# Message stage of a graph kernel: attributes turned into PSUM and masked there, messages three tiles to a bank

**Profiler page.** How to read it: one execution, slowest core, us unless ns; L and a number is a source line. 1 busy time by engine, 2 the same in 40 slices (tenths; PEclk the granted TensorE clock), 3 DMA queues, 4 the chain that set the end, 5 groups by cost and what they waited for, 6 DMA issues and landing times. The chain is left out here.

```text
span 4955.3 us, 109747 instructions
## 1 busy us (share of the span) xinstructions
PE 3725.4 (75%) x32221; PEld 2958.4 (60%) x32221; DVE 3997.7 (81%) x7155; ACT 1174.3 (24%) x3221; POOL 3124.9 (63%) x3256
## 2 busy tenths in 40 slices
PE   4777777778777777886999767777777777677775
PEld 3455555555555555666999655555555555555554
DVE  8999999999999999875888457777777777777775
ACT  1333333333333333330000411111111111111111
POOL 0577777777777777772000257777777777777774
PEclk8799888989898888987999878888888888888887
DMA  5344444444444444546999333333333333333332
GB/s 171 94 119 117 109 114 116 115 108 115 117 116 108 116 116 116 129 113 208 302 303 302 97 75 76 76 76 76 76 76 76 76 76 76 76 76 76 76 76 46
DMA packets 585275, 567.77 MB, mean 115 GB/s; under 512 B 180294, under 2 KB 473639, under 8 KB 584855
## 3 DMA queue, kind: packets, MB, share of 16 engines
q0 software_dynamic: 150528, 258.71, 19.5%
q1 hardware_dynamic: 401238, 230.91, 19.4%
q10 hardware_dynamic: 33408, 76.99, 4.8%
HBM read 407.78 MB, written 158.52 MB: 114 GB/s over the span
## 5 line engine op out<-in xcount | busy, mean ns | idle before, releaser
L1036 POOL DMA_INDIRECT messages<-stage,place x1568 | 1524.4, 972 | 593.5 <-issue 432.8
L2269 POOL DMA_INDIRECT q_fg<-f,q_index x1568 | 1533.0, 978 | 493.9 <-issue 460.0
L1338 PEld LDWEIGHTS ps_m<-by_attr,turned 128*128 128x128 f32 x6272 | 1016.2, 211 | 219.5 <-issue 138.9
L1338 PE MATMUL ps_m<-by_attr,turned 128*128 128x160 f32 x6272 | 1118.3, 336 | 9.3 <-DVE by_attr L1128 6.5
L2506 PE MATMUL q_ps_m<-q_prod,q_onehot_sh 128*32 128x160 f32 x12544 | 576.0, 330 | 545.3 <-DVE q_sums L2331 545.3
L2506 PEld LDWEIGHTS q_ps_m<-q_prod,q_onehot_sh 128*32 128x32 f32 x12544 | 397.4, 119 | 661.7 <-DVE q_sums L2331 559.9
L1247 ACT COPY stage<-ps_m 128x320 f32<-128x320 f32 x784 | 344.1, 440 | 1318.2 <-PE ps_m L1338 1313.8
L2331 DVE SCALAR_TENSOR_TENSOR q_sums<-q_ps_m,split_q,q_sums 128x161 f32 x784 | 301.2, 384 | 417.7 <-issue 345.1
L1128 DVE STREAM_TRANSPOSE by_attr<-by_node 128x2048 f32<-128x2048 f32 (+1 forms) x294 | 547.9, 1915 | 2.7 <-ACT by_node L1222 2.7
L1544 PE MATMUL ps_g<-rows_in,local 128*128 128x161 f32 x3328 | 459.1, 300 | 47.3 <-DVE local L1495 47.3
L1544 PEld LDWEIGHTS ps_g<-rows_in,local 128*128 128x128 f32 x3328 | 458.8, 190 | 47.9 <-DVE local L1495 47.9
(11 more groups left out here) (238 smaller groups left out, 3877.2 us busy)
## 6 DMA issues: line engine op xcount, KB each, us to landing
nat<-in_edge_attr SPq DMA_DIRECT2D x392, 256.0 KB
rows_in<-messages SPq DMA_DIRECT2D x208, 324.0 KB, 3.4
rows_in<-messages ACTq DMA_DIRECT2D x208, 324.0 KB, 3.5
messages<-stage,place POOLq DMA_INDIRECT x1568
q_fg<-f,q_index POOLq DMA_INDIRECT x1568
q_a<-in_edge_attr SPq DMA_DIRECT2D x196, 64.0 KB
messages<-zeros SPq DMA_DIRECT2D x25, 324.0 KB, 3.1
xw<-in_x SPq DMA_DIRECT2D x98, 80.0 KB
```

The source lines that it names most:

```text
L1036: nc.gpsimd.indirect_dma_start(out=msgs, out_offset=bass.IndirectOffsetOnAxis(ap=place[:, r, k:k + 1], axis=0), in_=stage[:, r, k, :], in_ ...
L1338: last = nc.tensor.matmul(ps_m[g % BANKS][:, k % 2 * D0:k % 2 * D0 + D0], turned[:, r, half, k * P:(k + 1) * P], by_attr[:, r, k, :, half] ...
L2269: nc.gpsimd.indirect_dma_start(out=fg[:, i, place_of(v), :], out_offset=None, in_=f_tab, in_offset=bass.IndirectOffsetOnAxis(ap=index[:, i ...
```

**Starting point.**

| what | before |
|---|---|
| median of 3 runs | 4956.37 us (4953.85 to 4958.17) |
| profiled execution, its own time | 4956.94 us |
| its span | 4955.3 us |
| VectorE (DVE) busy, whole span | 3997.7 us (81%) |
| TensorE (PE) busy | 3725.4 us (75%) |
| GpSimd (POOL) busy | 3124.9 us (63%) |
| ScalarE (ACT) busy | 1174.3 us (24%) |

**Task.**

```python
row, col = (edge_index[0], edge_index[1])
tp = fctp_messages(node_features[col], edge_attr_tensor, W1, W2, W3, W4)
messages = tp @ Wm + bm
agg = jax.ops.segment_sum(messages, row, num_segments=N_NODES)
upd = jnp.concatenate([node_features, agg], axis=-1) @ Wu + bu
return node_features + upd
```

```python
s1 = jnp.einsum('ea,eb,abc->ec', xs, es, W1) * (1.0 / np.sqrt(MUL0_N * MUL0_E))
s2 = jnp.einsum('eai,ebi,abc->ec', xv, ev, W2) * (1.0 / (np.sqrt(3.0) * np.sqrt(MUL1_N * MUL1_E)))
v1 = jnp.einsum('ea,ebi,abc->eci', xs, ev, W3) * (1.0 / np.sqrt(MUL0_N * MUL1_E))
v2 = jnp.einsum('eai,eb,abc->eci', xv, es, W4) * (1.0 / np.sqrt(MUL1_N * MUL0_E))
```

**Change tried.** Each edge's node number within its tile is written as bytes to DRAM in the prologue, and loaded for every epoch, broadcast to all partitions (`load_rel`); the 4-row form made by TensorE in the prologue is gone. `masks` turns the unmasked attributes once, four tiles at a time, into a PSUM bank (`nat_t`), and masks from there into both halves of `turned`. The four message banks of two tiles become three banks of three, three and two tiles, twice an epoch. The epoch's nodes are turned into the free columns of the third message bank, behind the second set of messages, and not into a bank of the node products. `step_b` and `step_c` become one step. `places` runs three deep, with two places for the running count. The `dst` numbers for the tables behind the stage get a tile of their own.

```diff
-            rel_t = sb("rel_t", [P, TILES, 4], mybir.dt.uint8)
+            rel_flat = nc.dram_tensor("edge_rel", (TILES * P,), mybir.dt.uint8, kind="Internal").ap()
+            rel_b = sb("rel_b", [P, 2, EP * P], mybir.dt.uint8)
...
+            def load_rel(sp, n, r):
+                of_epoch = rel_flat[bass.ds(n * EP * P, EP * P)].rearrange("(o b) -> o b", o=1)
+                sp.dma_start(rel_b[:, r, :], of_epoch.broadcast_to([P, EP * P])).then_inc(s_rel_b[r], 16)
...
+                        sp.wait_ge(s_rel8, 1)
+                        sp.dma_start(rel_flat[0:FULL * P * P].rearrange("(b p e) -> p b e", p=P, e=P), rel8[:, 0:FULL, :]).then_inc(s_rel_out, 16)
+                        sp.dma_start(rel_flat[FULL * P * P:].rearrange("(p e) -> p e", e=P), rel8[0:REST, FULL, :]).then_inc(s_rel_out, 16)
...
+                        act.wait_ge(s_rel, 3)
+                        nc.scalar.copy(rel8[:, :, :], rel[:, :, :]).then_inc(s_rel8, 1)
...
-                        for b in range(BLOCKS):
-                            act.wait_ge(s_rel_ps, b + 1)
-                            rows = P if b < FULL else REST
-                            nc.scalar.copy(rel_t[:, b * P:b * P + rows, :].rearrange("p t j -> p j t"), ps_rel[:, b % 2, :, 0:rows]).then_inc(s_rel_t, 1)
...
-                        for b in range(BLOCKS):
-                            rows = P if b < FULL else REST
-                            if b >= 2:
-                                pe.wait_ge(s_rel_t, b - 1)
-                            for j in range(4):
-                                for q in range(4):
-                                    last = nc.tensor.matmul(ps_rel[32 * q:32 * q + 32, b % 2, j, 0:rows], rel[0:rows, b, 32 * j:32 * j + 32], ident[0:rows, 0:rows],
-                                                            start=True, stop=True, tile_position=(0, 32 * q))
-                            last.then_inc(s_rel_ps, 1)
...
-                ps_m = [ps(f"ps_m{b}", [P, 512]) for b in range(4)]
+                ps_m = [ps(f"ps_m{b}", [P, 512]) for b in range(3)]
+                nat_t = ps("nat_t", [P, 4 * P])
...
+                ps_xt = ps_m[2][:, 2 * D0:2 * D0 + P]
+                ps_xz = [ps_m[2][32 * part:32 * part + 32, 2 * D0 + P:512] for part in range(2)]
+                TILES_OF = [slice(k, min(k + 3, half + 8)) for half in (0, 8) for k in range(half, half + 8, 3)]
+                SETS = len(TILES_OF)
+                CHUNKS0 = EP // 4
+                YEV = 13
...
                             def find(i):
-                                if i >= 2:
-                                    dve.wait_ge(s_took, t * UNITS + (i - 1))
+                                if i >= 3:
+                                    dve.wait_ge(s_took, t * UNITS + (i - 2))
                                 elif at is not None:
                                     dve.wait_ge(s_took, t * UNITS)
                                     dve.wait_ge(s_kept, t)
-                                nc.vector.tensor_scalar(eq[:, i % 2, :], bucket[:, cols], iota[:, bass.ds(key + i, 1)], None, ALU.is_equal).then_inc(s_eq, 1)
+                                nc.vector.tensor_scalar(eq[:, i % 3, :], bucket[:, cols], iota[:, bass.ds(key + i, 1)], None, ALU.is_equal).then_inc(s_eq, 1)
 
                             def count(i):
                                 dve.wait_ge(s_eq, t * UNITS + (i + 1))
+                                if i >= 2:
+                                    dve.wait_ge(s_took, t * UNITS + (i - 1))
+                                    dve.wait_ge(s_next, t * UNITS + (i - 1))
+                                elif at is not None:
+                                    dve.wait_ge(s_took, t * UNITS)
+                                    dve.wait_ge(s_next, t * UNITS)
+                                nc.vector.tensor_tensor_scan(ps_run[:, i % 2, :], ps_one.broadcast_to([P, SPANC]), eq[:, i % 3, :],
+                                                             next_place[:, bass.ds(key + i, 1)], ALU.mult, ALU.add).then_inc(s_run, 1)
+
+                            def take(i):
+                                dve.wait_ge(s_run, t * UNITS + (i + 1))
                                 if i:
                                     dve.wait_ge(s_took, t * UNITS + i)
-                                    dve.wait_ge(s_next, t * UNITS + i)
-                                elif at is not None:
-                                    dve.wait_ge(s_next, t * UNITS)
-                                nc.vector.tensor_tensor_scan(ps_run, ps_one.broadcast_to([P, SPANC]), eq[:, i % 2, :],
-                                                             next_place[:, bass.ds(key + i, 1)], ALU.mult, ALU.add).then_inc(s_run, 1)
-
-                            def take(i):
-                                dve.wait_ge(s_run, t * UNITS + (i + 1))
                                 dve.sem_inc(s_begun, 1)
-                                nc.vector.copy_predicated(found[:, :], bits[:, i % 2, :], ps_run).then_inc(s_took, 1)
-                                nc.vector.tensor_copy(next_place[:, bass.ds(key + i, 1)], ps_run[:, SPANC - 1:SPANC]).then_inc(s_next, 1)
+                                nc.vector.copy_predicated(found[:, :], bits[:, i % 3, :], ps_run[:, i % 2, :]).then_inc(s_took, 1)
+                                nc.vector.tensor_copy(next_place[:, bass.ds(key + i, 1)], ps_run[:, i % 2, SPANC - 1:SPANC]).then_inc(s_next, 1)
...
-                            if not first:
-                                dve.wait_ge(s_msg, n * PAIRS0)
-                            if not first:
-                                dve.wait_ge(s_mask, n * 2)
-                            nc.vector.tensor_copy(ps_rel, rel_t[:, bass.ds(n * EP, EP), :].rearrange("p t j -> p (t j)")).then_inc(s_at, 1)
-                            dve.wait_ge(s_at, n + 1)
-                            at = ps_rel.unsqueeze(2).broadcast_to([P, EP * 4, 32])
-                            for half in range(2):
-                                if not first or half:
-                                    dve.wait_ge(s_turn, n * 2 + half)
-                                nc.vector.scalar_tensor_tensor(masked[:, :, :], at, quarter[:, half:half + 1], nat[:, :, :].rearrange("p t (j w) -> p (t j) w", w=32),
-                                                               ALU.is_equal, ALU.mult).then_inc(s_mask, 1)
-                                dve.wait_ge(s_mask, n * 2 + (half + 1))
-                                nc.vector.transpose(turned[:, r, half, :], masked[:, :, :].rearrange("p t w -> p (t w)")).then_inc(s_turn, 1)
+                            for c in range(CHUNKS0):
+                                part = slice(c * 4 * P, c * 4 * P + 4 * P)
+                                if c or not first:
+                                    dve.wait_ge(s_mask, n * (2 * CHUNKS0) + 2 * c)
+                                nc.vector.transpose(nat_t[:, :], nat[:, 4 * c:4 * c + 4, :].rearrange("p t w -> p (t w)")).then_inc(s_nat_t, 1)
+                                if c == 0:
+                                    dve.wait_ge(s_rel_b[r], t * 16 + 16)
+                                    if not first:
+                                        dve.wait_ge(s_msg, n * SETS)
+                                dve.wait_ge(s_nat_t, n * CHUNKS0 + (c + 1))
+                                for half in range(2):
+                                    nc.vector.scalar_tensor_tensor(turned[:, r, half, part], rel_b[:, r, part], quarter[:, half:half + 1], nat_t[:, :],
+                                                                   ALU.is_equal, ALU.mult).then_inc(s_mask, 1)
...
+                        def message(n, r, g, ahead):
+                            act.wait_ge(s_msg, n * SETS + (SETS + g + 1))
+                            if g == 2 and ahead:
+                                turn_xt()
+                                turn_xz()
+                            tiles = TILES_OF[g]
+                            k = tiles.stop - tiles.start
+                            nc.scalar.copy(stage[:, r, tiles, 0:D0], ps_m[g % BANKS][:, 0:k * D0].rearrange("p (k c) -> p k c", k=k)).then_inc(s_mev, 1)
...
-                        def turn(t, r, first=False):
+                        def turn(t, r):
                             pe.wait_ge(s_xw[r], t * 16 + 16)
                             pe.wait_ge(s_sel, t * 2 + (r + 1))
-                            if not first:
-                                pe.wait_ge(s_ev, (t * 2 + r) * YEV - 4)
-                            nc.tensor.matmul(ps_y[2][:, 0:P], xw[:, r, 0:P], sel[:, r, :], start=True, stop=True)
-                            nc.tensor.matmul(ps_y[2][0:NV, P:2 * P], xw[:, r, P:D0], sel[:, r, :], start=True, stop=True).then_inc(s_xt_ps, 1)
+                            nc.tensor.matmul(ps_xt, xw[:, r, 0:P], sel[:, r, :], start=True, stop=True)
+                            for part in range(2):
```

(115 more changed lines are left out.)

87 lines of the change are left out of this document (39 added, 48 removed).

**Predicted.** VectorE was taken to bound the ranking epochs at 21.5 us, then GpSimd's scatters at 20.4 once VectorE fell to 19.9; some 84 epochs at 20.5 or 20.6 save 80 us, giving 4,878 us, range 4,854 to 4,925.

**Outcome.** Run time went down by 1.2%.

The changed kernel takes 4893.91 us (median of 6 runs, 4892.05 to 4897.11) against 4955.17 us before (6 runs, 4953.82 to 4958.17): the ratio is 0.9876, 95% interval 0.9863 to 0.9889, so it is 61 us faster.

What follows compares the result with a forecast made beforehand.

Steps and rivals of the forecast that it cites:

- The bound: Message stage: VectorE sets the pace at 21.5 us an epoch; after the change GpSimd's scatters do, at 20.4 us.
- The masks: VectorE, message stage: masking and turning the attributes falls from 9.6 us an epoch to near 8.7, 0.9 us less.
- the hand-overs: VectorE's masking in the message stage: eight hand-overs an epoch, some 0.15 us at each.
- The ranking: VectorE, message stage: three deep removes the 0.16 us wait ahead of each copy and more, some 0.7 us an epoch.
- TensorE's new order: TensorE, message stage: loses its wait for the node rows and stays under 20 us an epoch.
- ScalarE's turned copies: TensorE, message stage: pays about 1 us for the turned copies.
- 80 us for the stage: Message stage: total gain of 80 us, from the 84 epochs or so that rank.
- The epochs with ranking: Message stage: the 84 epochs or so that rank go from 21.5 us each to 20.5 or 20.6.
- The last 14 epochs: End of the message stage: already run near the scatter pace and gain little.
- The loads for the tables behind the stage: Behind the message stage: table loads start earlier, a few us.
- the case that was to speak against the gain: VectorE's small PSUM masks and transposes cost 3 us an epoch more, some 22.5 us; kernel 5,040 us; slower had chance 0.06.

**Why the prediction was right, and where its sum was off.**

**The main cause.** Before, VectorE set the pace of the message stage in the 84 of 98 epochs in which it also ranks, at 21.46 us an epoch. The change takes about 2 us an epoch from it (its own need, which is an epoch without its waits for other engines, fell from 21.3 us to 19.4), but only 0.77 us is gained, because GpSimd's scatters of the messages, 16 an epoch at one in 1.275 us, need about 20.65 us an epoch with their own gaps and were not faster in any run. With 1.29 us an epoch of other work added to GpSimd, the changed kernel took 129 us more, all of 98 x 1.29 = 126; the same addition cost the kernel before 64 us, and the two kernels, 61 us apart without it, then took 5023.11 and 5020.33 us. With the ranking put back to two deep, about 1 us of VectorE's work an epoch, the changed kernel stayed where it was (4894.46 us against 4893.91). The time between scatters beyond their steady spacing of 1.275 us, summed over the stage, fell from 95 us to 36 us; that difference of 59 us is the gain, within what runs differ by. Of the 36 us that are left, 32 lie in 13 long gaps that the scatters make at fixed numbers (below; three of them are longer than the rest, by 9 us together). With those gaps as they were, the stage runs within 4 us of what the scatters allow.

**The bound was named rightly.** The prediction said that VectorE leads, that GpSimd stands next at 20.4 us an epoch, and that GpSimd would take over; this is what the runs show, and not luck. The waits show the takeover: ScalarE waited 85.7 us in 400 until a buffer of `stage` had been scattered, and the waits of VectorE and TensorE stand behind that one.

**The masks: sum right, parts not.** The prediction had 9.6 us an epoch for masking and turning the attributes before and 8.7 after. The timeline of VectorE before, from the small copy to the turning of the node products:

```profile
1019.50 0.23 DVE L1113 CAST ps_at<-rel_t 128x64 f32 x1
...
1019.77 2.35 DVE L1119 SCALAR_TENSOR_TENSOR masked<-ps_at,quarter,nat 128x2048 f32<-128x2048 f32 x1
...
1022.15 2.31 DVE L1122 STREAM_TRANSPOSE turned<-masked 128x2048 f32<-128x2048 f32 x1
...
1029.12 5.59 DVE L1128 STREAM_TRANSPOSE by_attr<-by_node 128x2048 f32<-128x2048 f32 x3
```

is 1019.50 to 1029.12, 9.62 us; and after:

```profile
1005.62 0.72 DVE L1128 STREAM_TRANSPOSE nat_t<-nat 128x512 f32<-128x512 f32 x1
...
1006.37 1.41 DVE L1135 SCALAR_TENSOR_TENSOR turned<-rel_b,quarter,nat_t 128x512 f32<-128x512 uint8 x2
...
1007.81 0.73 DVE L1128 STREAM_TRANSPOSE nat_t<-nat 128x512 f32<-128x512 f32 x1
...
1008.57 1.40 DVE L1135 SCALAR_TENSOR_TENSOR turned<-rel_b,quarter,nat_t 128x512 f32<-128x512 uint8 x2
...
1014.30 5.62 DVE L1142 STREAM_TRANSPOSE by_attr<-by_node 128x2048 f32<-128x2048 f32 x3
```

1005.62 to 1014.30, 8.68 us. The parts were off both ways. A mask of 512 columns takes 744 ns, and a pair 1.41 us, so that the second starts 0.66 us after the first, where the prediction had 0.6; a turn takes 0.73, where it had 0.65; and the hand-overs that it put at 0.15 us each are 0.03. Smaller pieces cost more by their sum: 2,048 columns took 2,351 ns in one instruction and take 4 x 744 = 2,976 in four, 208 ns more for each instruction added. As the two of a pair overlap, VectorE is held less: 4 x 1.41 us against 2 x 2.35, 0.16 us for each of the six added. (The inputs differ too, so this is not a measure of a fixed cost alone.) The Trainium skill, page "VectorE: DVE Perf Modes", section on the TRN2 errata, gives a fixed cost and a cost by column for each instruction, and by it a 512-column instruction from PSUM to SBUF would be, as an estimate, (120 + 512) / 0.96 = 658 ns. This trace agrees in kind and has 744.

**The ranking: under-sized, and unpaid.** For the ranking three deep the prediction took 0.7 us an epoch, the 0.16 us wait ahead of each copy and some of the rest. Over the whole stage, the epochs that rank three buckets went from 4.9 us to 4.0 for it, and those with four from 6.6 to 5.4 (means of 41 each): 1.0 us on average. So VectorE's need fell to 19.4 us and not to the 19.9 of the prediction, and this changed nothing, since the scatters were already behind it. Put alone into the kernel before, the ranking gave 49 of the 61 us (4907.75 us), and without it the change gave all of them (4894.46). So the two parts do not add up: either one brings VectorE's need to 20.4 us, just under the scatters' 20.65, and the second buys time in which VectorE waits. With both, VectorE was busy 366 of 400 us, with the ranking put back 374.

**TensorE's new order: no gain was shown for it.** In the kernel before, TensorE waited 33.0 us in 200 ahead of the node turn, 18.7 of them for the selection by VectorE and 14.3 for the node rows (900 to 1,100 us):

```profile
L1304 PE MATMUL ps_y<-sel,xw 128*128 128x128 f32 x19 | 6.6, 437 | 33.0 <-DVE sel L1136 18.7 <-DMA xw<-in_x 14.3
```

With the turn behind the second set of messages that wait is gone, as predicted, and TensorE waits 37.1 us in 200 for ScalarE's turned copies instead. That is 3.8 us an epoch where the prediction had about 1; ScalarE, in its turn, often stands there until a buffer has been scattered, and the shortest of these waits are 0.7 us, so part of the rest is likely the scatters' wait handed on; how much was not measured. The kernel with the ranking alone, in which TensorE's order is the old one, was 14 us slower than the changed one. There VectorE's need is only 0.3 us under the scatters' pace, and it may be cause enough for this, but how much TensorE's order has in it was not separated, and the masks were not run without it either.

**Where the sum was off.** The prediction had 80 us for the stage, and the last scatter came 61 us earlier. (1) The epochs with ranking went to 20.69 us and not to 20.5 or 20.6: 84 x 0.77 = 65 us. It had left out the gap that the scatters make every 112th time (below), a quarter of a microsecond an epoch. (2) The last 14 epochs took 296.0 us and not 289.6, 6 us lost, in two gaps of 5.9 and 6.6 us; in the kernel with the ranking put back they took 289.0 us, so this is not a cost of the change that every run pays. (3) The loads for the tables behind the stage do start earlier, as predicted, 58 us ahead of the last scatter where it was 53, but this was worth nothing: the tables were ready at 2,174 us, and the stage ended with its last scatter at 2,197 (2,232 and 2,257 before). The first scatter came 2 us earlier, and the part behind the last scatter, which the change does not touch, was 4 us shorter in this execution; why was not looked into. Two small slips in the arithmetic changed nothing: 80 us off 4,956 are 4,876 and not the 4,878 that was forecast, and the case that was to speak against the gain, 3 us more on an epoch of 19.9, is 22.9 us and not 22.5, some 5,070 us and not 5,040.

**What to carry to other kernels.**

Before you cut the busiest engine's work, find the pace of the second one where it waits for nobody, and count the gain only down to that, with its rare long gaps included; here 2 us of work an epoch bought 0.8 us of time. Two cuts of the same engine that each reach the next limit are worth one of them: take the simpler (here the ranking, a few lines, for 49 of 61 us) and spend the rest of the effort on the new limit. To prove which engine sets the pace, add a known amount of work to it, in both kernels: here the changed one paid all of it and the one before half.

**What was not expected of the hardware.**

**The scatters have a period of their own.** In all six traces there is a gap at the same scatters, ahead of number 114 and then of every 112th (7 epochs), whatever the other engines do. In the changed kernel's timeline of GpSimd:

```profile
1031.00 0.97 POOL L1048 DMA_INDIRECT messages<-stage,place  x1 [0.30 <-issue]
1032.28 0.97 POOL L1048 DMA_INDIRECT messages<-stage,place  x1 [0.30 <-issue]
1035.40 0.97 POOL L1048 DMA_INDIRECT messages<-stage,place  x1 [2.15 <-issue]
```

From 1032.28 to 1035.40 are 3.12 us instead of 1.275, and no engine is named for the wait. Ten of the 13 gaps of this trace were 2.9 to 3.3 us, the other three 5.5 to 6.6. By 7 epochs it is (3.1 - 1.275) / 7 = 0.26 us an epoch. Its cause stays open; the gathers of a later stage, as many and also issued by GpSimd, have no such gap in the trace. That the spacing of 1.275 us is GpSimd's own work for each scatter fits the Trainium skill, page "GPSIMD Engine Reference", section 4, "When to use GPSIMD", which says that cores of GpSimd generate the descriptors of a DMA issued through it; the traces show only the 0.97 us busy and 0.30 of issue, and not what is done in them.

**TensorE ran slower, and no cost of it is seen.** Its mean granted clock from 400 to 800 us fell from 0.90 to 0.83. It now often stands about 3 us before its first six matmuls of the node products, as here:

```profile
1014.83 4.08 PE L1320 MATMUL ps_y<-w_xy,xt 64*128 64x512 f32 x6 [3.00 <-ACT xz L1235]
```

and in the kernel before:

```profile
1018.27 2.18 PE L1308 MATMUL ps_y<-w_xy,xt 64*128 64x512 f32 x6
```

Two stretches of the changed kernel (start and end, length, then busy time of TensorE, its weight loads, VectorE, ScalarE and GpSimd, TensorE's granted clock, DMA share, GB/s):

```profile
1014.80:1018.90 4.10, 4.07 (x7) 1.06 (x7) 4.10 (x3) 0.43 (x1) 3.19 (x4) 0.50 1.16 229
...
1024.80:1026.90 2.10, 2.10 (x11) 0.97 (x10) 2.03 (x4) 0.43 (x1) 1.76 (x2) 1.00 0.24 79
```

The first is those six matmuls, at a granted clock of 0.50, the 1.2 GHz level, and the second a later stretch of the same epoch at 1.00, the 2.4 GHz level. Ahead of the first one TensorE had stood idle for 3.0 us. The six took 4.08 us; in the kernel before the six took 2.18 us, at a granted clock of 1.00 and right behind other work. That kernel had a pause of its own, 3.6 us ahead of the node turn, and the 16 message matmuls behind it took 3.51 us, where the next 16 took 2.52. What the lower clock costs is not seen in the time: the stage runs within 4 us of the scatters' own pace, their long gaps included.
